# The drain of a decoder's last attention: gate products split and the order of work per slot changed

## What was changed

Only slots 16 to 22 get a new order; the slots before keep theirs, with two renamed waits and a second buffer for the turned rows (`rows`, taken in turn). In the drain:

- TensorE makes the products that need only the rows (three gates' and the own output's) first, and the three that need the cell later, into the same sums. The gates' sums move to banks 0 and 1, where the scores were, and the output projection, the turned heads and the turned rows get regions of their own.
- VectorE does the cell first, then the division by the sums, then the output's sum (before: output's sum, division, cell).
- ScalarE takes the three tanh right behind the exponentials, ahead of the copies of `O` and `ONT`; the copy of the own output goes last and has its own semaphore. From slot 19 on the turned row goes ahead of the cell's products on TensorE, and its copy ahead of the tanh on ScalarE.

```diff
     def gate_bank(t):
-        return banks[:, 6 if t % 2 == 0 else 5, :]
+        return banks[:, t % 2, :] if t >= N else banks[:, 6 if t % 2 == 0 else 5, :]
...
+        def gates_of_rows(z, t):
+            bank = gate_bank(t)
+            pe.wait_ge(xr_ready, z + 1)
+            pe.wait_ge(own_ready, z - 1)
+            nc.tensor.matmul(bank[:, 3 * S:4 * S], rows[:, z % 2, :], sb["r_wo"][:], start=True, stop=True)
+            for k in range(3):
+                nc.tensor.matmul(bank[:, k * S:(k + 1) * S], sb["r_w"][:, k * D:(k + 1) * D], rows[:, z % 2, :],
+                                 start=False, stop=False, skip_group_check=True)
+
+        def gates_of_cell(z, t):
+            bank = gate_bank(t)
+            pe.wait_ge(c_ready, z + 1)
+            for k in range(3):
+                last = nc.tensor.matmul(bank[:, k * S:(k + 1) * S], sb["r_u"][:, k * D:(k + 1) * D], sb["c2"][:],
+                                        start=False, stop=True, skip_group_check=True)
+            last.then_inc(gates_done, 1)
+
+        def drain(t):                                             # TensorE
+            i, o, n, y, zx, zg = t - 1, t - 2, t - 3, t - 4, t - 5, t - 6
+            if has(i):
+                shifted_scores(i, 0)
+            if has(zg):
+                gates_of_rows(zg, t)
+            if has(n):
+                pe.wait_ge(o_ready, n + 1)
+                for u in range(2):
+                    last = nc.tensor.transpose(OT_ps[:, u * S:(u + 1) * S], sb["O"][:, u * S:(u + 1) * S], sb["ident"][:])
+                last.then_inc(ot_done, 1)
+            if has(i):
+                shifted_scores(i, 1)
+            if has(y):
+                pe.wait_ge(ont_ready, y + 1)
+                after(pe, y_ready, y)
+                nc.tensor.matmul(output_at(t), sb["ONT"][:], stage(y)["o"][:], start=True, stop=True).then_inc(out_done, 1)
+            if has(zx) and t >= N + 3:
+                turned_row(zx, t)
+            if has(zg):
+                gates_of_cell(zg, t)
+            if has(o):
+                values(o)
+            if has(n):
+                pe.wait_ge(on_ready, n + 1)
...
+                nc.tensor.transpose(heads_turned(t), sb["ON"][:], sb["ident"][:]).then_inc(ont_done, 1)
+            if has(zx) and t < N + 3:
+                turned_row(zx, t)
...
+        def drain(t):                                             # ScalarE
+            i, o, n, zx, zg = t - 1, t - 2, t - 3, t - 5, t - 6
+            if has(i):
+                exps(i, 0)
+                exps(i, 1)
+            if has(zx) and t >= N + 3:
+                row_out(zx, t)
+            if has(zg):
+                gates_out(zg)
+            if has(o):
...
+                nc.scalar.activation(sb["O"][:], O_ps, ACT.Copy).then_inc(o_ready, 1)
+            if has(n):
...
+                nc.scalar.activation(sb["ONT"][:], heads_turned(t), ACT.Copy).then_inc(ont_ready, 1)
+            if has(zx) and t < N + 3:
+                row_out(zx, t)
+            if has(zg):
+                own_out(zg)
...
+            if steps and has(t - 7) and t >= N:                   # VectorE's slot
+                cell(t - 7)
+            if has(n) and t >= N and steps:
+                normalised_heads(n)
             if has(y):
                 dve.wait_ge(out_done, y + 1)
                 dve.wait_ge(xb_ready, y + 1)
                 after(dve, x_new, y - 1)
-                nc.vector.tensor_tensor(Ys[y % 2][:], Y_ps, sb["XB"][:, y % 2, :], ALU.add).then_inc(y_ready, 1)
...
+                nc.vector.tensor_tensor(Ys[y % 2][:], output_at(t), sb["XB"][:, y % 2, :], ALU.add).then_inc(y_ready, 1)
...
-            if steps and has(t - 7):
+            if steps and has(t - 7) and t < N:
                 cell(t - 7)
```

More of the change, by code:

```diff
@@ L309, in turned, with output_at, heads_turned @@
     def turned(t):
-        return banks[:, 0, 0:S] if routes and t >= N else xr_ps
+        if t >= N:
+            return banks[:, 0, 0:S] if routes else banks[:, 6, 0:S]
+        return xr_ps
     def gathered(t):
         return banks[:, 1, 0:TOP] if routes and t >= N else O_ps[:, 0:TOP]
+    def output_at(t):
+        return banks[:, 5, 0:S] if steps and t >= N else Y_ps
+    def heads_turned(t):
+        return banks[:, 3, 0:S] if steps and t > N else ONT_ps
     def gate_bank(t):
-        return banks[:, 6 if t % 2 == 0 else 5, :]
+        return banks[:, t % 2, :] if t >= N else banks[:, 6 if t % 2 == 0 else 5, :]
     def sem(what):
         return ctx.enter_context(nc.semaphore(f"{name}_{what}"))
+    rows = sb["xrs"]
     xt_done, xt_ready, qk_done, k_ready = sem("xt_done"), sem("xt_ready"), sem("qk_done"), sem("k_ready")
@@ L341, in small_head_attention @@
     if steps:
-        gates_done, gates_ready, terms, c_ready = (
-            sem(n) for n in ("gates_done", "gates_ready", "terms", "c_ready"))
+        gates_done, gates_ready, own_ready, terms, c_ready = (
+            sem(n) for n in ("gates_done", "gates_ready", "own_ready", "terms", "c_ready"))
     if routes:
@@ L489, in gates @@
                 gate = bank[:, k * S:(k + 1) * S]
-                nc.tensor.matmul(gate, sb["r_w"][:, k * D:(k + 1) * D], sb["xr"][:], start=True, stop=False)
+                nc.tensor.matmul(gate, sb["r_w"][:, k * D:(k + 1) * D], rows[:, z % 2, :], start=True, stop=False)
                 nc.tensor.matmul(gate, sb["r_u"][:, k * D:(k + 1) * D], sb["c2"][:], start=False, stop=True)
-            nc.tensor.matmul(bank[:, 3 * S:4 * S], sb["xr"][:], sb["r_wo"][:], start=True, stop=True)\
+            nc.tensor.matmul(bank[:, 3 * S:4 * S], rows[:, z % 2, :], sb["r_wo"][:], start=True, stop=True)\
@@ new lines, in gates_of_cell @@
+        def gates_of_cell(z, t):
[30 more added lines that the diff above has]
+                pe.wait_ge(on_ready, n + 1)
+                if t == N:
+                    pe.wait_ge(o_ready, o + 1)
+                nc.tensor.transpose(heads_turned(t), sb["ON"][:], sb["ident"][:]).then_inc(ont_done, 1)
+            if has(zx) and t < N + 3:
+                turned_row(zx, t)
@@ L495, in ranking, with turned_row @@
+        def turned_row(zx, t):
+            pe.wait_ge(x_new, zx + 1)
+            nc.tensor.transpose(turned(t), X[:, zx % B, :], sb["ident"][:]).then_inc(xr_done, 1)
         def ranking(t):
@@ L558, in slot @@
                     if steps:
-                        after(pe, gates_ready, zg)
+                        after(pe, own_ready, zg)
                     values_projected(t + 2)
@@ L624, in _ @@
         if held is not None:
-            held["tensor"] = slot
+            held["tensor"], held["tensor drain"] = slot, drain
             held["freed"] = {"turned": xt_ready, "projected": k_ready, "maxima": mt_ready}
@@ L664, in gates_out, with own_out, row_out @@
             for k, (gate, bias, scale) in enumerate((("fg", "r_bf", 0.5), ("ig", "r_bi", 0.5), ("gg", "r_bc", 1.0))):
-                nc.scalar.activation(sb[gate][:], bank[:, k * S:(k + 1) * S], ACT.Tanh, bias=sb[bias][:], scale=scale)
-            nc.scalar.activation(own_outputs[:, z, :], bank[:, 3 * S:4 * S], ACT.Copy).then_inc(gates_ready, 1)
+                last = nc.scalar.activation(sb[gate][:], bank[:, k * S:(k + 1) * S], ACT.Tanh, bias=sb[bias][:], scale=scale)
+            last.then_inc(gates_ready, 1)
+        def own_out(z):
+            bank = gate_bank(z + 6)
+            nc.scalar.activation(own_outputs[:, z, :], bank[:, 3 * S:4 * S], ACT.Copy).then_inc(own_ready, 1)
+        def drain(t):
[8 more added lines that the diff above has]
+            if has(o):
+                act.wait_ge(pv_done, o + 1)
+                after(act, ot_done, o)
+                nc.scalar.activation(sb["O"][:], O_ps, ACT.Copy).then_inc(o_ready, 1)
+            if has(n):
+                act.wait_ge(ont_done, n + 1)
+                after(act, out_done, n)
+                nc.scalar.activation(sb["ONT"][:], heads_turned(t), ACT.Copy).then_inc(ont_ready, 1)
[3 more added lines that the diff above has]
+                own_out(zg)
+        def row_out(zx, t):
+            act.wait_ge(xr_done, zx + 1)
+            nc.scalar.activation(rows[:, zx % 2, :], turned(t), ACT.Copy).then_inc(xr_ready, 1)
         def chosen_out(z):
@@ L734, in slot @@
                 gates_out(zg)
+                own_out(zg)
             if steps and has(zx):
                 act.wait_ge(xr_done, zx + 1)
-                nc.scalar.activation(sb["xr"][:], xr_ps, ACT.Copy).then_inc(xr_ready, 1)
+                nc.scalar.activation(rows[:, zx % 2, :], xr_ps, ACT.Copy).then_inc(xr_ready, 1)
             if routed(zx):
@@ L761, in _ @@
         if held is not None:
-            held["scalar"] = slot
+            held["scalar"], held["scalar drain"] = slot, drain
             return
@@ L795, in slot @@
                 after(dve, x_new, y - 1)
-                nc.vector.tensor_tensor(Ys[y % 2][:], Y_ps, sb["XB"][:, y % 2, :], ALU.add).then_inc(y_ready, 1)
[L797 to L804, removed]
```

(21 more changed lines are left out.)

## The computation

```python
x = _layernorm(x + _L1_xattn_ref(x, ctx_1024, mask_BxS2_ik0, ...))   # 16 heads of 8 columns
x = _layernorm(x + _L1_ffn_ref(x, ...))

def step(c, xt):                                  # _L1_ffn_ref, once for each of the 16 batches
    ft = jax.nn.sigmoid(xt @ wf.T + c @ uf.T + bf)
    it = jax.nn.sigmoid(xt @ wi.T + c @ ui.T + bi)
    gt = jnp.tanh(xt @ wc.T + c @ uc.T + bc)
    c = ft * c + it * gt
    return (c, None)
c_final, _ = lax.scan(step, c0, x)
h = jnp.tanh(jnp.einsum('tbi,oi->tbo', x, wo) + c_final @ uo.T + bo)
```

## The kernel as it stood

| what | value |
|---|---|
| time, median of 3 runs | 684.56 us (682.87 to 686.5) |
| the profiled execution's own time | 683.71 us |
| its span in the trace | 681.7 us |
| busy share of the span: PE, DVE, ACT, POOL | 84%, 75%, 57%, 43% |
| granted TensorE clock, 640 to 650, 650 to 660, 660 to 670 us | 1.00, 0.66, 0.54 |
| slot 16 begins (first product of batch 15's shifted scores) | 631.98 us |
| first gate product of slots 16 to 21 | 635.87, 640.67, 645.44, 649.75, 654.38, 659.66 us |
| last cell begins its last operation | 663.59 us |

### Its profile

How to read it: one execution, slowest core, us unless ns; L and a number is a source line. 1 busy time by engine, 2 the same in 40 slices (tenths; PEclk the granted TensorE clock), 3 DMA queues, 4 the chain that set the end, 5 groups by cost and what they waited for, 6 DMA issues and landing times. The chain is left out here.

```text
span 681.7 us, 18974 instructions
## 1 busy us (share of the span) xinstructions
PE 573.7 (84%) x7349; PEld 459.5 (67%) x7376; DVE 509.6 (75%) x1206; ACT 386.1 (57%) x817; POOL 294.5 (43%) x501
## 2 busy tenths in 40 slices
PE   1588899999998879878999999999998689998750
PEld 1356677777766666657888877888786467777640
DVE  5468888777877787876888888677766878888327
ACT  1468866556655411337656676666675457766423
POOL 1224566555542321123444555555466435532305
PEclk9879999999999898989999999999999889999965
DMA  4355655322320000000000000000001132230002
GB/s 141 90 165 157 190 133 131 73 56 49 73 63 3 1 1 1 1 0 1 2 1 1 2 1 1 2 1 1 1 2 48 48 87 64 49 87 3 1 0 62
DMA packets 41224, 30.63 MB, mean 45 GB/s; under 512 B 2736, under 2 KB 39344, under 8 KB 40496
## 3 DMA queue, kind: packets, MB, share of 16 engines
q1 hardware_dynamic: 40704, 29.13, 16.3%
q10 hardware_dynamic: 432, 0.29, 0.2%
HBM read 9.49 MB, written 1.05 MB: 15 GB/s over the span
## 5 line engine op out<-in xcount | busy, mean ns | idle before, releaser
L771 DVE TENSOR_REDUCE mx<-banks 128x8 f32<-128x1024 f32 x96 | 117.2, 1221 | 49.2 <-PE banks L410 48.8
L1834 POOL TENSOR_TENSOR P<-P,rinv 128x1024 f32<-128x1024 f32 x32 | 60.9, 1902 | 70.4 <-DVE rinv L1715 70.4
L1458 PE MATMUL banks<-xT,loaded_last 128*128 128x128 f32 x512 | 66.4, 278 | 1.9 <-ACT VW L1138 0.8
L637 ACT ACTIVATE PT<-banks 128x1024 f32<-128x1024 f32 x48 | 49.3, 1028 | 25.4 <-PE banks L428 25.1
L1458 PEld LDWEIGHTS banks<-xT,loaded_last 128*128 128x128 f32 x512 | 60.7, 192 | 4.3 <-issue 2.0
L637 ACT ACTIVATE P<-banks 128x1024 f32<-128x1024 f32 x48 | 49.5, 1031 | 23.7 <-PE banks L428 23.6
L900 POOL TENSOR_TENSOR ve<-mv,eps 128x1 f32<-128x1 f32 x48 | 9.2, 192 | 122.1 <-DVE mv L826 122.1
L1606 ACT ACTIVATE QW<-banks,d_qbs,d_qs 128x128 f32<-128x128 f32 x128 | 48.1, 460 | 15.5 <-PE banks L1458 15.5
L428 PE MATMUL banks<-big,minus 64*128 64x128 bf16 x768 | 54.9, 220 | 0.0
L1598 ACT ACTIVATE PT<-banks 128x1024 f32<-128x1024 f32 x32 | 32.8, 1025 | 34.8 <-PE banks L1439 34.7
L1711 DVE TENSOR_REDUCE rsum<-P 128x8 f32<-128x1024 f32 x32 | 39.0, 1218 | 17.1 <-ACT P L1593 17.0
(11 more groups left out here) (326 smaller groups left out, 1611.3 us busy)
## 6 DMA issues: line engine op xcount, KB each, us to landing
KW<-big SPq DMA_DIRECT2D x102, 128.0 KB, 2.6
VW<-big SPq DMA_DIRECT2D x42, 128.0 KB, 2.6
loaded_last<-in_last_dram SPq DMA_DIRECT2D x2, 768.0 KB, 4.8
loaded_late<-in_late_dram SPq DMA_DIRECT2D x1, 1026.0 KB, 5.9
loaded_late<-in_late_dram SPq DMA_DIRECT2D x1, 1025.5 KB, 5.9
ctx<-in_ctxT_dram SPq DMA_DIRECT2D x1, 1024.0 KB, 5.1
QW<-in_repeat_dram SPq DMA_DIRECT2D x1, 1024.0 KB, 6.6
kmask<-in_mask_BxS_ik_dram SPq DMA_DIRECT2D x1, 1024.0 KB, 5.3
```

The source lines that it names most:

```text
L637: nc.scalar.activation(probs[b % 2][:, u, :, :].rearrange("p h q -> p (h q)"), T_ps.rearrange("p a c -> p (a c)"), ACT.Exp).then_inc(exp_r ...
L771: nc.vector.tensor_reduce(sb["mx16"][:, :, 4 * g:4 * g + 4], S_ps.rearrange("p j (e k) -> p j e k", k=S), op=ALU.max, axis=AX.X).then_inc( ...
L1458: last = nc.tensor.matmul(bank[:, e * S:(e + 1) * S], weight[:, pair * 128:(pair + 1) * 128], sb["xT"][:, q, :], start=True, stop=True)
L1834: nc.gpsimd.tensor_tensor(sb["P"][:, u, :, :], sb["P"][:, u, :, :], bc(sb["rinv"][:, u, :], 2, S), ALU.mult).then_inc(p_ready, 1)
```

## Forecast, written ahead of the run

The prediction took the recurrence alone to bound the kernel from about 649 us to the last cell. Savings of 1.5 us in slots 16 to 18 and 3.2 in the last three steps, about 5, gave 679.6 us, range 676.5 to 683.

## On the chip

Run time went down by 1.2%.

| | before | after |
|---|---|---|
| time, median of 4 runs each | 683.71 us (682.34 to 686.5) | 675.61 us (673.41 to 676.09) |
| ratio of the times, 95% interval | | 0.9875 [0.9852, 0.9898] |
| span of the profiled execution | 681.7 us | 671.6 us |
| slot 16 begins, cell 12 ends, cell 15 ends | 631.98, 649.65, 663.88 us | 629.98, 645.02, 654.15 us |

What follows compares the result with a forecast made beforehand.

Steps and rivals of the forecast that it cites:

- bound by the recurrence alone: From about 649 us to the last cell, only gate products, tanh and cell set the time; drain savings are kernel savings.
- A step costs 2.8 us at the high clock: Late step after the change: 2.8 to 3.5 us, with products 0.9 at the high clock, 1.6 at the low one.
- The copy that leaves the path: In a late step, the change takes the copy, some 0.17 us, off the path.
- The three steps were put at 9.3 us: Last three steps, slots 19 to 21: 9.3 us at the high clock, about 11 at the low, against some 14.2 before.
- batch 15's norm: In slots 19 to 21, row products fill TensorE's waits, but for batch 15 the norm's chain still delays them a little.
- mostly low is likely: Last three steps: granted clock 0.66 from 650 to 660 us before, so mostly low expected after; 3.2 us saved.
- the prediction's sum: Whole gain: 1.5 us from slots 16 to 18 plus 3.2 from the last three steps, called about 5 us.
- Slots 16 to 18 gain 1.5 us: Slots 16 to 18: 1.5 us in all from the earlier cell and tanh; the late row copy still delays row products.
- The estimate for slot 17: TensorE has about 4.1 us of work in slot 17 in either order.
- The tail saves nothing: Tail from 664.21 us, when the product with the last cell runs: no saving of its own in the sum.
- This danger: Row products ahead of heads' transposes stretch slots 16 to 18 about 1 us each, low clock earlier: 685.5 us; slower 0.06.

## Afterwards

### Why the prediction was right in its direction and too small

The main cause of the 8.1 us is the new order of work in a slot, not the split of the products. With the split taken out and all else of the change kept, the kernel took 677.99 us against 684.17, 6.2 us less. With the split kept and ScalarE and VectorE put back to their old orders it took 691.6, 7.4 us more. With ScalarE's order alone put back 2.4 us of the gain were left, with VectorE's alone 1.6. The new order unties the recurrence from the rest of the slot: the tanh no longer stand behind the copies on ScalarE, nor the cell behind the output's sum on VectorE. All four kernels keep TensorE's other two moves (the cell's products ahead of the product with the values, the output product behind the second half of the shifted scores) and the new places in the banks, so what ScalarE's and VectorE's orders give without those is not shown.

**The kernel is bound by the recurrence alone from about 649 us to the last cell, and what the drain saves, the kernel saves.** Right. The drain up to the last cell and the tail behind it saved 8.10 us in the traces, the times 8.1 (7.0 to 10.1).

**A step costs 2.8 us at the high clock: 0.9 of products, 0.9 of tanh, 0.8 of cell, 0.2 of gaps.** Right: the last two steps took 2.77 and 2.76 us, the last of them with 0.97 of products, 0.92 of tanh and 0.81 of cell. The copy that leaves the path was put at 0.17 us a step; 0.19 was measured (3.84 us a step at the high clock with the old order, 3.65 with the new one and the split taken out). The three steps were put at 9.3 us for the high clock and measured 9.13. Their delay sat elsewhere than forecast, though: not at batch 15's norm but in the first of the three, which took 3.60 us, because slot 19's row products waited until 644.56 for the row's copy and stand ahead of the cell's products.

**The granted clock was 0.66 from 650 to 660 us, so mostly low is likely, which gives about 11 us for the last three steps and a saving of 3.2.** This is the step that failed, and the largest error: 1.9 of the 3.4 us by which the prediction's sum, 1.5 + 3.2 = 4.7, falls short of 8.1. The clock of the kernel before was carried over to a kernel with another order. After the change it was 1.00 to the last cell, and the last three steps took 9.13 us and saved 5.10. What the low clock had cost the kernel before was measured by itself: filling TensorE's waits there with products of constants held the clock at 1.00, cut these steps from 14.23 to 11.52 us and made the kernel 2.1 to 4.0 us faster. The prediction had priced the high clock too: with 9.3 us in place of 11 its sum gives 6.4 us.

**Slots 16 to 18 gain 1.5 us, since TensorE has about 4.1 us of work in slot 17 in either order.** Too small: they gained 2.63 us. The estimate for slot 17 held; that slot took 4.12 us from row products to row products, where it had taken 4.77 from the first gate product to the next slot's. But 2.25 of the 2.63 us had come by the end of cell 10, 8.59 us after the begin of slot 16 before and 6.34 after, and slot 16 had no term of its own in the sum. The work is the same (11.74 us of PE busy time in the three slots before, 11.66 after); what left is waiting, and it left without the split too (14.84 us with the split taken out, 15.04 with it, 17.67 before).

**The tail saves nothing.** It saved 0.37 us, of which 0.31 is its one product at the high clock (0.46 us instead of 0.77); the prediction gave no reason for nothing.

**The row products ahead of the heads' transposes may stretch slots 16 to 18 by about 1 us each, while the low clock starts earlier.** This danger was real, and larger than was said; the new orders on ScalarE and VectorE avert it. With these two put back and the split kept, slots 16 to 18 took 27.10 us instead of 17.67. The cell, behind the output's sum on VectorE, waits for an output product that now stands behind the row products; these wait for a row's copy that stands behind the tanh on ScalarE; and the tanh stand behind a copy of the product with the values, which now stands behind the cell's products. So the waits close a ring, and it passes through the values' new place on TensorE as well as through the row products; what either costs by itself was not run. The Trainium skill, page "PSUM — Partial Sum Buffer", section "Engine vs sequencer instructions", says that the queues of ScalarE, VectorE and GpSimd are strictly first in, first out and that matmuls start in program order. The trace with VectorE's order put back agrees for VectorE: the cell's inputs were ready at 639.92 us and the cell began at 643.77, behind a sum that another engine held back.

**What each part is worth.** Counted by the traces in this order, of the 8.10 us the new orders give 2.63 us in the first three slots and about 0.6 in the last three steps (the copy off the path, 0.19 a step). The high clock gives 2.71 us there, and the split about 1.8 (three times 3.65 less 9.13). The tail gives 0.37. These parts don't stand alone. The 2.71 us are the low clock's price with seven products on the path; with three, the prediction's own sum puts it at 1.7 (11 less 9.3). And the split with TensorE's other moves costs 7.4 us where ScalarE and VectorE keep their old orders. Of the two orders, putting back VectorE's alone left 1.6 us of the gain (interval 0 to 3.1), putting back ScalarE's alone 2.4 (1.4 to 3.3).

**What stays open.** That the split adds to the orders' gain rests on the drains of two traces (26.87 us without it, 24.17 with it); the ratios, 0.9908 [0.9882, 0.9935] and 0.9875 [0.9852, 0.9898], overlap. Why the clock held in the changed kernel is not shown. Shorter waits of TensorE don't explain it by themselves: with VectorE's order put back the engine waited 1.60 us three times between 636 and 651 us, and the clock was 1.00 from slot 16 to the last cell; with ScalarE's order put back no wait in the same slots was longer than 1.42 us, and the clock was 0.91 there. Each of these is one trace.

### What to carry to other kernels

When a product is moved ahead on one engine, follow what each of the other engines does first in that stretch: on engines that work in program order, an operation that is early on one engine and late on the next can close a ring, and the move then costs time until the order is changed on all of them. Put the recurrence first on every engine, and the work that only follows it behind. For the time of a changed stretch, don't carry over the clock of the old one: price it at both levels, from rows at each, and let the forecast weigh both.

### What the runs showed of the hardware that was not expected

In the kernel before, TensorE's clock fell while the engine was at work, not while it waited: in one run of seven products, the first late step's, they came 0.22 to 0.23 us apart from 650.05 to 650.50 and 0.43 us apart from 650.85 on.

```profile
650.27 0.39 PE L490 MATMUL banks<-xr,loaded_late 128*128 128x128 f32 x2
...
650.85 0.64 PE L490 MATMUL banks<-xr,loaded_late 128*128 128x128 f32 x2
```

With the split taken out of the changed kernel the same happened within the last step. The Trainium skill, page "TensorE: Matmul & The Clock Gate", part 1, says that the clock has just two levels, 1.2 and 2.4 GHz; the two spacings, 0.22 and 0.43 us, agree. The fall in the kernel before wasn't announced by one long wait: the longest wait of TensorE from slot 16 to the fall was 1.64 us, at a granted clock of 1.00. Nor did such a wait bring a fall each time: with VectorE's order put back there were three waits of 1.60 us in slots 16 to 18, and the clock stayed at 1.00.
